# Two-layer transformer on one core: opening in one block, early reload of projection weights, SiLU read from PSUM

## Chip, cores and metric

The kernel runs on one core of a Trainium2 chip. The metric is the device time of one execution in microseconds (us). Before the change it is 2622.77 us, the median of three runs (2617.27 to 2623.25).

## What is computed

Two transformer layers on x of 2 batches by 1024 tokens by 128 channels, all in 32-bit floats. Cut to what the change touches:

```python
mod = (_silu(L0_c) @ L0_wmod).reshape(...)          # sa, ca, ga, sb, cb, gb; the same for L1
h = _layernorm(x) * (1 + ca) + sa
x = x + ga * _L0_attn_ref(h, ...)                   # cosine attention, 16 heads, scale exp(min(logit_scale, log 100)), bias b_out
h = _layernorm(x) * (1 + cb) + sb
x = x + gb * _L0_ffn_ref(h, ...)                    # 8 experts, top 2
h = _layernorm(x) * (1 + ca) + sa
x = x + ga * _L1_attn_ref(h, ...)                   # rotary attention; a small perceptron over the 16 heads refines the scores
h = _layernorm(x) * (1 + cb) + sb
# second expert layer: 32 experts, top 8, for each expert e
g = jnp.minimum(g, 7.0); u = jnp.clip(u, -7.0, 7.0)
h = jax.nn.silu(g) * u
out = sum over e of w[t, e] * (h @ down_proj[e].T)   # plus a shared expert
```

## The kernel before

The program is a row of blocks. In a block each engine has a list of its own (TensorE = PE, VectorE = DVE, ScalarE = ACT, GpSimd = POOL, SyncE = SP, which here issues nearly all DMAs), kept in order by semaphores that are written out by hand; at a block's end all engines meet. An engine executes its list in order, so a wait holds up everything behind it on that engine.

**The opening** is three blocks. `modulation` (L74) loads the condition vectors `cT`, the modulation weights `W`, then the bias row, X, `ident` and `tri`, forms SiLU of the condition on ACT and DVE, multiplies it on PE (L168, L171) and makes from the products the scale, shift and gates (L145 to L160). `layer_norm` (L178) then sums X (L204), centres it, squares it on ACT, sums the squares (L212, L214), takes the power -1/2 on POOL (L230), multiplies (L217), transposes on PE (L237) and scales and shifts out of PSUM on ACT and DVE (L248, L219); DVE adds the attention's bias into X at last (L223). SP meanwhile issues the projection weights `w_qkv`, `w_out` and `hscale` (L1782 to L1784). The third block (L1786 to L1823) zeroes three small tables, makes the attention's scale `hscale` and shift `room`, and writes zeros into the expert slots in device memory (L1801). After it `project_qkv` begins with a copy of 128 tokens on DVE (L440), on which PE's first matmul (L311) waits.

**The second attention** runs `project_qkv` and `refined_attention` for batch 0 and then for batch 1. One large tile, `arena`, holds the scores; during the projections its beginning holds the queries and, behind them, `w_qkv`, `cos` and `sin`. The attention overwrites these, so batch 1 loads them anew (L1860 to L1862), at the beginning of its own `project_qkv`, where PE waits for them:

```python
if load is not None:
    load(sp)                       # SP, in project_qkv of batch 1
...
pe.wait_ge(*weights)               # PE, ahead of the first matmul
```

In the attention, `work` (six slots of 128x1024) holds the perceptron's hidden values: DVE writes them (L1643), ACT applies GELU (L1569), PE reads them in the refining matmuls (L1510). `stage` (128x1024) and half of `xT` take the scores on their way to `arena` by DMA (L1632, L1469). Both are used up long before the end of a batch, when the last query tile goes through exponentials, transposes, values (L1536) and the output projection (L1544).

**The second expert layer** (`second_experts`, L1042) goes through 64 units: 16 pairs of experts times 4 groups of 512 tokens. In each unit PE makes gate and up products (L1146, L1148) into PSUM, two buffers each, and the down product of two units earlier (L1154). In between:

```python
DVE: g = min(Gp, 7)          # L1250, out of PSUM
ACT: a = Silu(g)             # L1198
DVE: u = clip(Up, -7, 7)     # L1254, out of PSUM
DVE: u = u * WB              # L1257, WB: the tokens' weights for the pair of experts
DVE: h = u * a               # L1265, read by PE's down product
```

PE's gate matmul of unit n waits until DVE has taken gate and up of unit n - 2 out of PSUM. WB is loaded by SP two pairs ahead (L1090).

Of the kernel before, what the change touches and what calls it, by code (L numbers as in the profile page):

```python
# [4 lines left out]

# [9 lines left out]
ALU = mybir.AluOpType  # L15
# [58 lines left out]
def modulation(core, X, ident, tri, ones, expo, mod, gate, rows):  # L74

    nc, ins = core.nc, core.ins
    cond_in, rest_in, ones_made, condT_ready, modulated, act_step, dve_step = core.signals(
        "cond_in rest_in ones_made condT_ready modulated act_step dve_step")  # L80
    core.clear_signals()
    LB = 2 * B
    with ExitStack() as c:
# [6 lines left out]
        t3 = sb("mod_t3", [P, LB * D])  # L90
        ps_m = core.psum(c, "mod_pm", 12 * B)
        ps_g = core.psum(c, "mod_pg", LB * D)
        block = c.enter_context(nc.Block())

        @block.sync
        def _(sp):
# [3 lines left out]
            for l, name in enumerate(("L0", "L1")):  # L100
                sp.dma_start(W[:, l, :], ins[name + "_wmod"]).then_inc(cond_in, 16)
            sp.dma_start(rows[:, 0, :], ins["L0_attn_b_out"].rearrange("(a d) -> a d", a=1).to_broadcast([P, D])).then_inc(rest_in, 16)
            sp.dma_start(X[:, :, :], ins["L0_attn_x"].rearrange("b (t p) d -> p (b t) d", p=P)).then_inc(rest_in, 16)
# [5 lines left out]
        def _(pool):  # L109
            nc.gpsimd.memset(ones[:, :], 1.0).then_inc(ones_made, 1)  # L110
            nc.gpsimd.memset(expo[:, :], -0.5).then_inc(ones_made, 1)
            pool.wait_ge(ones_made, 2)

# [4 lines left out]

        @block.vector
        def _(dve):  # L120
            count = 0

            def then(ins_):

                nonlocal count
                ins_.then_inc(dve_step, 1)
                count += 1
                dve.wait_ge(dve_step, count)

            dve.wait_ge(act_step, 1)
            then(nc.vector.tensor_scalar(e[:, :], e[:, :], 1.0, None, op0=ALU.add))
            then(nc.vector.reciprocal(e[:, :], e[:, :]))
            then(nc.vector.tensor_tensor(cT[:, :], cT[:, :], e[:, :], op=ALU.mult))
            nc.vector.tensor_copy(cb[:, :, :], cT[:, :].unsqueeze(2).to_broadcast([P, LB, P])).then_inc(condT_ready, 1)

            def push(x, g, a, size):

                nc.vector.tensor_scalar(a, x, 0.0, 2.0, op0=ALU.is_ge, op1=ALU.mult).then_inc(dve_step, 1)
                then(nc.vector.scalar_tensor_tensor(size, x, -1.0, g, op0=ALU.mult, op1=ALU.max))  # L140
                then(nc.vector.tensor_scalar(size, size, 0.25, None, op0=ALU.max))
                then(nc.vector.scalar_tensor_tensor(g, a, -1.0, size, op0=ALU.add, op1=ALU.mult))

            dve.wait_ge(modulated, 1)
            nc.vector.tensor_copy(mod[:, :, :, :], ps_m[:, :].rearrange("p (l k b) -> p l k b", l=2, b=B)).then_inc(dve_step, 1)  # L145
            count += 1
            flat = gate[:, :, :, :].rearrange("p l b d -> p (l b d)")
            then(nc.vector.tensor_copy(flat, ps_g[:, :]))
            for k in (1, 4):
                nc.vector.tensor_scalar(mod[:, :, k, :], mod[:, :, k, :], 1.0, None, op0=ALU.add).then_inc(dve_step, 1)  # L150
            count += 2
            for k in (2, 5):
                x = mod[:, :, k, :]
                count += 1
# [1752 lines left out]
```

## Time and profile before

| | us |
|---|---|
| median of three runs (lowest, highest) | 2622.77 (2617.27, 2623.25) |
| the profiled execution, its time | 2626.03 |
| its span, first to last instruction | 2624.1 |
| PE busy in the span | 2243.1 |
| DVE busy | 1718.1 |
| ACT busy | 1285.2 |
| POOL busy | 546.7 |

The profiled execution took 1.9 us more than its span and 3.3 us more than the median. Times in the rows below count from the span's start. Stages follow one another with all engines meeting in between, so busy shares over the whole span say little; a stage is read by its own timeline. Opening: 0 to 41.6 us. First attention: to about 735. First experts: to about 913. Second attention: 915.9 to 2388, batch 1 from 1658.4. Second experts with their layer norm: 2389 to the end; the 64 units from 2440.

### The profile page before, as it was taken

The numbers are of one execution on the slowest core, as the hardware profiler recorded it, in microseconds if no ns is written. First come the engines' busy times: TensorE is split into PE (matmuls) and PEld (weight loads), VectorE is DVE, ScalarE is ACT, GpSimd is POOL, SyncE is SP. The second block draws the span as 40 slices with busy tenths as digits, with TensorE's granted clock in tenths as the row PEclk, the third lists the DMA queues.
The fourth block names the chain that finished last, engine by engine and source line by source line (L and its number), as shares of the span: only waits on it lengthen the run. The fifth ranks groups of instructions, "written<-read, shape, count | busy, mean of one in ns | idle before, by whom it ended". The sixth has DMA issues, their size and how long they took to land. (4 is left out here: it accounts for less than half of the span.)

```text
span 2624.1 us, 38449 instructions
## 1 busy us (share of the span) xinstructions
PE 2243.1 (85%) x13813; PEld 1013.6 (39%) x13813; DVE 1718.1 (65%) x3276; ACT 1285.2 (49%) x2024; POOL 546.7 (21%) x727
## 2 busy tenths in 40 slices
PE   5999989999957587988879888878889788887998
PEld 3433334333256442433333423523333334235433
DVE  5677767777741365785756566457857566674898
ACT  3655436554423143675655637237646557373221
POOL 0000000000023453341313223343323233231000
PEclk9999999999968788998988989989989899898999
DMA  3000000000054225212223040142113130401443
GB/s 103 1 19 1 1 1 0 0 1 1 1 138 137 59 77 128 56 48 72 67 53 77 24 102 1 61 121 73 53 45 93 37 90 12 102 17 63 100 96 81
DMA packets 127022, 145.08 MB, mean 55 GB/s; under 512 B 20161, under 2 KB 97633, under 8 KB 124385
## 3 DMA queue, kind: packets, MB, share of 16 engines
q1 hardware_dynamic: 124800, 138.59, 20.1%
q0 software_dynamic: 2048, 4.20, 0.5%
q8 instruction: 107, 1.75, 0.3%
q14 instruction: 67, 0.54, 0.1%
HBM read 50.85 MB, written 20.59 MB: 27 GB/s over the span
## 5 line engine op out<-in xcount | busy, mean ns | idle before, releaser
L1569 ACT ACTIVATE work<-work 128x1024 f32<-128x1024 f32 (+24 forms) x304 | 280.8, 932 | 447.7 <-DVE work L1643 447.0
L1643 DVE TENSOR_TENSOR work<-ps,hid_tab 128x512 f32<-128x512 f32 (+30 forms) x768 | 353.7, 511 | 190.3 <-PE ps L1500 188.7
L1614 POOL TENSOR_TENSOR arena<-arena,score_tab 128x512 f32<-128x512 f32 (+27 forms) x384 | 360.8, 942 | 506.0 <-PE ps L1500 506.0
L1500 PE MATMUL ps<-arena,kron 64*128 64x512 f32 (+24 forms) x1216 | 328.6, 621 | 94.2 <-DMA arena<-xT 83.3
L565 ACT ACTIVATE ca_p<-ca_s,exp_shift 128x1024 f32<-128x1024 f32 x256 | 271.6, 1111 | 250.8 <-PE ca_s L508 250.7
L1510 PE MATMUL ps<-work,kron 128*64 128x512 f32 (+24 forms) x1216 | 306.2, 582 | 67.8 <-ACT work L1569 36.6
L577 DVE TENSOR_TENSOR ca_acc<-ca_acc,ca_p 128x1024 f32<-128x1024 f32 x192 | 233.1, 1214 | 72.1 <-ACT ca_p L565 65.1
L508 PE MATMUL ca_s<-qT,kT 64*128 64x512 f32 x1024 | 258.6, 624 | 3.9 <-PEq L66 3.6
L519 PE MATMUL ca_o<-ca_p,V 128*64 128x512 f32 x1024 | 247.5, 605 | 0.0
L1525 PE MATMUL ps<-ident,arena 128*128 128x128 f32 x1152 | 208.0, 305 | 22.3 <-ACT arena L1581 10.8
L1525 PEld LDWEIGHTS ps<-ident,arena 128*128 128x128 f32 x1152 | 131.8, 149 | 231.3 <-issue 183.9
L1653 DVE CUSTOM_DVE_ANT_0 arena<-ps,arena 128x512 f32<-128x512 f32 (+27 forms) x384 | 190.5, 512 | 35.1 <-PE ps L1510 34.0
L1581 ACT ACTIVATE arena<-ps 128x512 f32<-128x512 f32 (+3 forms) x384 | 169.9, 484 | 56.8 <-PE ps L1525 54.9
L1485 PE MATMUL ps<-kT,qs 64*32 64x512 f32 (+7 forms) x3072 | 173.7, 514 | 12.6 <-DVE stage L1632 6.9
L1573 ACT ACTIVATE arena<-arena,nmax 128x576 f32<-128x576 f32 (+47 forms) x256 | 183.0, 717 | 0.5
L1500 PEld LDWEIGHTS ps<-arena,kron 64*128 64x128 f32 x1216 | 99.0, 198 | 204.6 <-issue 118.9
L230 POOL TENSOR_TENSOR ln_v<-ln_v,expo 128x8 f32<-128x8 f32 x8 | 13.0, 1641 | 791.3 <-DVE ln_v L214 791.3
L1510 PEld LDWEIGHTS ps<-work,kron 128*64 128x64 f32 x1216 | 63.9, 139 | 266.5 <-ACT work L1569 134.4
L1632 DVE TENSOR_SCALAR stage<-ps 128x1024 f32<-128x1024 f32 (+7 forms) x96 | 87.5, 911 | 116.9 <-issue 59.9
L508 PEld LDWEIGHTS ca_s<-qT,kT 64*128 64x128 f32 x1024 | 89.8, 189 | 168.1 <-issue 88.9
L1536 PE MATMUL ps<-arena,V 128*64 128x128 f32 x2304 | 130.9, 273 | 3.9 <-ACT arena L1581 3.9
L1536 PEld LDWEIGHTS ps<-arena,V 128*64 128x64 f32 x2304 | 126.7, 137 | 16.3 <-issue 10.1
(255 smaller groups left out, 2862.0 us busy)
## 6 DMA issues: line engine op xcount, KB each, us to landing
arena<-stage SPq DMA_DIRECT2D x80, 256.0 KB, 3.7
arena<-xT SPq DMA_DIRECT2D x80, 256.0 KB, 3.7
wb<-expert_weights SPq DMA_DIRECT2D x32, 512.0 KB, 6.4
queries<-arena SPq DMA_DIRECT2D x16, 512.0 KB, 3.5
qs<-queries SPq DMA_DIRECT2D x14, 512.0 KB, 4.5
arena<-stage SPq DMA_DIRECT2D x16, 224.0 KB, 3.4
arena<-xT SPq DMA_DIRECT2D x16, 224.0 KB, 3.4
second_weights<-second SPq DMA_DIRECT2D x1, 3472.0 KB, 15.3
```

What stands on the lines that cost most here:

```text
L508: last = nc.tensor.matmul(S[n % 2][:, s * BANK:(s + 1) * BANK], kT[r, a, kb * P:(kb + 1) * P], qT[r, a, half * BANK:(half + 1) * BANK], st ...
L519: last = nc.tensor.matmul(O[g % 2][DH * s:DH * s + DH, :], V[:, kb, 2 * a + s, :], probs[n % RING][:, s * BANK:(s + 1) * BANK], start=(kb ...
L565: nc.scalar.activation(probs[n % RING][:, :], S[n % 2][:, :], ACT.Exp, bias=room[:, a:a + 1]).then_inc(exp_made, 1)
L577: nc.vector.tensor_tensor(acc[g % 2][:, :], before[:, :], probs[n % RING][:, :], op=ALU.add).then_inc(acc_step, 1)
L1500: last = nc.tensor.matmul(hp(m, a)[:, 0:groups * w].rearrange("p (g w) -> p g w", g=groups), kron1[half, :], F(n)[half, :, :], start=True, ...
L1510: last = nc.tensor.matmul(rp[64 * a:64 * a + 64, 0:w], kron2[:, 0:64], hs(n)[:, a * BANK:a * BANK + w], start=True, stop=True)
L1525: last = nc.tensor.transpose(z(t)[:, (c - c0) * P:(c - c0 + 1) * P], rows[:, g, at:at + P], ident[:, :])
L1536: last = nc.tensor.matmul(O(j // 4)[DH * (h % 2):DH * (h % 2) + DH, (j % 4) * P:(j % 4 + 1) * P], V[:, jb, h, :], heads[:, :, :, h // NP, ...
L1569: nc.scalar.activation(h2, h2, ACT.Gelu).then_inc(gelu_made, 1)
L1614: last = nc.gpsimd.tensor_tensor(f, f, score_tab[:, start:start + w], op=ALU.add)
L1643: last = nc.vector.tensor_tensor(hs(n)[:, a * BANK + i * w:a * BANK + i * w + w], hp(m, a)[:, i * w:i * w + w], hid_tab[:, start:start + w ...
L1653: last = nc.vector.tensor_tensor_reduce(out=f, in0=rp[:, i * w:i * w + w], in1=f, scale=1.0, scalar=2 * NEG, op0=ALU.add, op1=ALU.max, acc ...
```

## The change

Three separate parts.

1. `modulation`, the first `layer_norm` and the third block become one block, `opening`. X is issued ahead of the bias row; `hscale`, `w_qkv`, `w_out`, then `tri`, then the zeroing of the slots follow on SP. DVE zeroes the tables first, runs the layer norm as soon as X has landed, and makes scale and shift when the normalizing is done; the gates and the bias come last.
2. In the second attention `w_qkv` lies in `work`, `cos` and `sin` in `stage`; batch 1's loads are issued by SP at the end of batch 0's list of `refined_attention`. The projection's and the layer norm's temporary tiles lie in `arena`. All projections, those of the first attention too, have a wait for their weights on PE.
3. In the second experts ACT takes SiLU straight out of PSUM, and DVE caps the result at SiLU(7) while multiplying it with WB; SiLU's values at or below that cap are those of arguments up to 7.

The matmuls of the scores, tiles of 64 by 32, and the perceptron's are the same lines before and after.

```diff
+def opening(core, X, xT, ident, ..., hscale, room, tables, loads, slot_x, slots_zeroed):
...
         @block.sync
...
+            sp.dma_start(X[:, :, :], ...).then_inc(x_in, 16)
+            sp.dma_start(ident[:, :], ins["const_ident"]).then_inc(ident_in, 16)
             sp.dma_start(rows[:, 0, :], ...).then_inc(rest_in, 16)
-            sp.dma_start(X[:, :, :], ...).then_inc(rest_in, 16)
-            sp.dma_start(ident[:, :], ins["const_ident"]).then_inc(rest_in, 16)
+            sp.dma_start(hscale[:, :], ...).then_inc(rest_in, 16)
+            loads(sp)
             sp.dma_start(tri[:, :], ins["const_tri"]).then_inc(rest_in, 16)
-            sp.wait_ge(rest_in, 64)
+            sp.wait_ge(zero_made, 1)
+            for k in range(TOP0):
+                sp.dma_start(slot_x[k][0:HALF0, :]...).then_inc(slots_zeroed, 16)
+            sp.wait_ge(rest_in, 48)
...
         @block.vector
...
+            dve.wait_ge(rest_in, 48)
+            nc.vector.tensor_scalar(hscale[:, :], hscale[:, :], ..., op0=ALU.min).then_inc(clipped, 1)
+            for b in range(B):
+                dve.wait_ge(powered, b + 1)
+                nc.vector.tensor_tensor(xc[:, of(b), :], xc[:, of(b), :], wide(v, b), op=ALU.mult).then_inc(normed, 1)
...
 def project_qkv(...):
-                if load is not None:
-                    load(sp)
...
-            if layer == 1:
-                pe.wait_ge(*weights)
+            pe.wait_ge(*weights)
...
 def second_experts(...):
+    SILU_LIMIT = float(np.float32(LIMIT / (1.0 + math.exp(-LIMIT))))
...
-                    sp.wait_ge(u_scaled, (m - 1) * NJ)
+                    sp.wait_ge(g_scaled, (m - 1) * NJ)
...
-                    pe.wait_ge(g_cut, n - R + 1)
+                    pe.wait_ge(silu_made, n - R + 1)
                     pe.wait_ge(u_cut, n - R + 1)
...
-                act.wait_ge(g_cut, n + 1)
+                act.wait_ge(g_made, n + 1)
                 if n >= R:
-                    act.wait_ge(prod_made, n - R + 1)
-                nc.scalar.activation(a[n % R][:, :], g[n % R][:, :], ACT.Silu).then_inc(silu_made, 1)
+                    act.wait_ge(g_scaled, n - R + 1)
+                nc.scalar.activation(a[n % R][:, :], Gp[n % R][:, :], ACT.Silu).then_inc(silu_made, 1)
...
-                dve.wait_ge(g_made, n + 1)
-                nc.vector.tensor_scalar(g[n % R][:, :], Gp[n % R][:, :], LIMIT, None, op0=ALU.min).then_inc(g_cut, 1)
+                dve.wait_ge(silu_made, n + 1)
+                dve.wait_ge(wb_in[m % 2], 32 * (m // 2 + 1))
+                nc.vector.scalar_tensor_tensor(g[n % R][:, :], a[n % R][:, :], SILU_LIMIT, WB[m % 2][:, j * BANK:(j + 1) * BANK],
+                                               op0=ALU.min, op1=ALU.mult).then_inc(g_scaled, 1)
...
-                nc.vector.tensor_tensor(u[n % R][:, :], u[n % R][:, :], WB[m % 2][:, j * BANK:(j + 1) * BANK],
-                                        op=ALU.mult).then_inc(u_scaled, 1)
...
-                nc.vector.tensor_tensor(h[n % R][:, :], u[n % R][:, :], a[n % R][:, :], op=ALU.mult).then_inc(prod_made, 1)
+                nc.vector.tensor_tensor(h[n % R][:, :], u[n % R][:, :], g[n % R][:, :], op=ALU.mult).then_inc(prod_made, 1)
...
 def refined_attention(..., work, own, spare, reload=None):
+            if reload is not None:
+                sp.wait_ge(f_in[0], 32 * ((J + 1) // 2))
+                sp.wait_ge(r_made, U)
+                reload(sp)
...
-                w_qkv = arena[:, NP * N:NP * N + 3 * INNER]
+                w_qkv = work[:, 0:3, :].rearrange("p a n -> p (a n)")
+                cos, sin = (own[:, at:at + NT * DH // 2]... for at in (0, NT * DH // 2))
+                free = arena[:, NP * N:]
```

How the instructions move, at three places. First SP in the opening, in the kernel before (its three blocks are parted by the branches):

```order
L99 DMA mod_cT<-L_c 128x2x1 x2
L101 DMA mod_w<-L_wmod 128x768 x2
L102 DMA rows<-L_attn_b_out 128x128
L103 DMA X<-L_attn_x 128x16x128
L104 DMA ident<-const_ident 128x128
L105 DMA tri<-const_tri 128x128
L83 UNCONDITIONAL_BRANCH
```

and in the changed kernel:

```order
L105 DMA mod_cT<-L_c 128x2x1 x2
L107 DMA mod_w<-L_wmod 128x768 x2
L108 DMA X<-L_attn_x 128x16x128
L109 DMA ident<-const_ident 128x128
L110 DMA rows<-L_attn_b_out 128x128
L111 DMA hscale<-L_attn_logit_scale 128x16
L1854 DMA w_qkv<-L_attn_w_qkv 128x3072
L1855 DMA w_out<-L_attn_w_out 128x8x128
L113 DMA tri<-const_tri 128x128
L116 DMA slot_rows<-zero 128x20x128 x2
```

X moved ahead of one small DMA, and `tri` behind the weights. On DVE, in the same block of the changed kernel, around the normalizing (`mod` holds shift and scale, `exp_shift` is `room`):

```order
L197 TENSOR_REDUCE ln_v<-ln_sq 128x8
L199 TENSOR_SCALAR ln_v<-ln_v 128x8
L197 TENSOR_REDUCE ln_v<-ln_sq 128x8
L199 TENSOR_SCALAR ln_v<-ln_v 128x8
L202 TENSOR_SCALAR hscale<-hscale 128x16
L205 TENSOR_TENSOR ln_xc<-ln_xc,ln_v 128x1024 x2
L208 COPY mod<-mod_pm 128x24
L210 TENSOR_SCALAR mod<-mod 128x2x2 x2
L215 TENSOR_SCALAR xT<-ln_ps_37,mod 128x512
L220 TENSOR_TENSOR exp_shift<-hscale 128x8
```

The clipping of `hscale`, which stood in the third block, now stands in front of the normalizing (L205), and with it the wait for bias row, `hscale` and `tri`. SP at the end of batch 0 of the second attention, in the changed kernel (before, the last five DMAs stood behind the block's end, at L1860 to L1862):

```order
L1538 DMA arena<-stage 16x8x512 x2
L1538 DMA arena<-xT 16x8x512 x2
L1899 DMA work<-L_attn_w_qkv 128x1024 x3
L1900 DMA stage<-const_cos 128x256
L1901 DMA stage<-const_sin 128x256
L1497 UNCONDITIONAL_BRANCH
```

The reload moved in front of the block's end. On DVE at the first of the 64 units (`rk` and `w` belong to the router ahead of them), before:

```order
L1241 TENSOR_SCALAR rk<-rk 128x512
L1242 TENSOR_TENSOR w<-w,rk 128x512
L1250 TENSOR_SCALAR g<-gp 128x512
L1254 TENSOR_SCALAR u<-up 128x512
L1257 TENSOR_TENSOR u<-u,wb 128x512
L1265 TENSOR_TENSOR h<-u,a 128x512
```

and in the changed kernel:

```order
L1315 TENSOR_SCALAR rk<-rk 128x512
L1316 TENSOR_TENSOR w<-w,rk 128x512
L1325 SCALAR_TENSOR_TENSOR g<-a,wb 128x512
L1328 TENSOR_SCALAR u<-up 128x512
L1335 TENSOR_TENSOR h<-u,g 128x512
```

Four instructions a unit became three, and the first of them follows ACT.

## Rows read from the trace of the kernel before

**Rows 1.** Page, busy time by engine, share of the span, instructions

```profile
PE 2243.1 (85%) x13813; PEld 1013.6 (39%) x13813; DVE 1718.1 (65%) x3276; ACT 1285.2 (49%) x2024; POOL 546.7 (21%) x727
```

**Rows 2.** Timeline of the opening: start us, us, engine, line, operation [idle before <-releaser]

```profile
3.71 0.88 SPq L103 DMA_DIRECT2D X<-L_attn_x  x1
...
15.26 0.68 DVE L148 COPY gate<-mod_pg 128x512 f32<-128x512 f32 x1
...
20.04 0.29 DVE L160 TENSOR_TENSOR rows<-rows,gate 128x128 f32<-128x128 f32 x1
...
21.20 2.35 DVE L204 TENSOR_REDUCE ln_m<-X 128x8 f32<-128x1024 f32 x2 [0.87 <-PEq L66]
...
28.71 0.17 DVE L214 TENSOR_SCALAR ln_v<-ln_v 128x8 f32<-128x8 f32 x1
...
33.45 0.81 DVE L219 TENSOR_SCALAR xT<-ln_ps,mod 128x512 f32<-128x512 f32 x1 [1.32 <-PE ln_ps L237]
...
34.17 2.35 DVE L223 TENSOR_TENSOR X<-X,rows 128x1024 f32<-128x1024 f32 x2
...
38.10 0.17 DVE L1813 TENSOR_TENSOR exp_shift<-hscale 128x8 f32<-128x8 f32 x1 [0.28 <-ACT hscale L1823]
...
41.58 0.23 DVE L440 COPY qkv_x<-xT 128x128 f32<-128x128 f32 x1 [2.82 <-PEq L66]
```

**Rows 3.** DMA issues, 0 to 45 us: KB each, us from issue to landing

```profile
w_qkv<-L_attn_w_qkv SPq DMA_DIRECT2D x1, 1536.0 KB, 6.6
...
w_out<-L_attn_w_out SPq DMA_DIRECT2D x1, 512.0 KB, 7.3
...
tri<-const_tri SPq DMA_DIRECT2D x1, 64.0 KB, 4.0
...
X<-L_attn_x SPq DMA_DIRECT2D x1, 0.5 KB, 6.9
```

**Rows 4.** Timeline from the last refining matmuls of batch 0 into batch 1's projections

```profile
1624.21 1.08 PE L1510 MATMUL ps<-work,kron 128*64 128x512 f32 x4 [0.88 <-DVE mx L1653]
...
1654.92 2.05 PE L1544 MATMUL ps<-w_out,arena 128*128 128x128 f32 x16 [0.79 <-DVE arena L1681]
...
1658.42 0.23 DVE L440 COPY qkv_x<-xT 128x128 f32<-128x128 f32 x1 [0.79 <-PEq L66]
...
1665.48 3.78 PE L311 MATMUL qkv_u<-arena,qkv_x 128*128 128x512 f32 x4 [8.51 <-DMA arena<-const_sin]
...
1672.09 1.88 PE L311 MATMUL qkv_u<-arena,qkv_x 128*128 128x512 f32 x4
...
1676.64 4.69 POOL L303 TENSOR_TENSOR qkv_qk<-qkv_qk,qkv_sq 128x1024 f32<-128x1024 f32 x2 [2.50 <-DVE qkv_qk L435]
```

**Rows 5.** Windows there: us, busy PE PEld DVE ACT POOL, PEclk, DMA share, GB/s

```profile
1657.00:1659.00 2.00, 0.00 (x0) 0.00 (x0) 0.81 (x3) 0.00 (x0) 0.00 (x0) 1.00 0.00 0
...
1663.00:1665.00 2.00, 0.00 (x0) 0.00 (x0) 0.00 (x0) 0.00 (x0) 0.00 (x0) 0.50 0.81 309
```

**Rows 6.** Timeline of the second experts: units 0, 4, 8 and 63

```profile
2440.37 1.02 PE L1146 MATMUL gp<-xT,second 128*128 128x512 f32 x2
...
2443.13 0.69 DVE L1257 TENSOR_TENSOR u<-u,wb 128x512 f32<-128x512 f32 x1 [0.15 <-DMA wb<-expert_weights]
...
2448.96 1.02 PE L1146 MATMUL gp<-xT,second 128*128 128x512 f32 x2
...
2459.26 1.02 PE L1146 MATMUL gp<-xT,second 128*128 128x512 f32 x2
...
2604.92 1.10 PE L1146 MATMUL gp<-xT,second 128*128 128x512 f32 x2
...
2611.58 1.12 PE L1154 MATMUL y<-h,second 128*128 128x512 f32 x2 [1.52 <-DVE h L1265]
```

**Rows 7.** Groups by line: busy us, mean ns | idle before, releaser

```profile
L1186 ACT ACTIVATE a<-gp 128x512 f32<-128x512 f32 x8 | 4.8, 597 | 10.6 <-PE gp L1107 10.6
...
L142 DVE SCALAR_TENSOR_TENSOR gate<-mod_t,mod_t 128x512 f32<-128x512 f32 x1 | 0.7, 693 | 0.0
```

More of the change, by code:

```diff
@@ L6 @@
+import math
 from contextlib import ExitStack
@@ L69, in _, with opening @@
                 sp.sem_clear(range(nums[0], nums[-1] + 1))
[L74 removed]
+def opening(core, X, xT, ident, tri, ones, zero, expo, mod, gate, rows, hscale, room, tables, loads, slot_x, slots_zeroed):
     nc, ins = core.nc, core.ins
[L79 to L80 removed]
+    (cond_in, x_in, ident_in, rest_in, ones_made, zero_made, condT_ready, modulated, scale_made, act_step, dve_step, cleared, clipped, scaled,
+     summed, averaged, centered, squared, sq_summed, powered, normed, biased, xhatT, evac) = core.signals(
+        "cond_in x_in ident_in rest_in ones_made zero_made condT_ready modulated scale_made act_step dve_step cleared clipped scaled "
+        "summed averaged centered squared sq_summed powered normed biased xhatT evac")
     core.clear_signals()
@@ new lines, in _ @@
+            for b in range(B):
+                act.wait_ge(centered, b + 1)
+                nc.scalar.activation(sq[:, of(b), :], xc[:, of(b), :], ACT.Square).then_inc(squared, 1)
+            act.wait_ge(clipped, 1)
+            nc.scalar.activation(hscale[:, :], hscale[:, :], ACT.Exp).then_inc(scaled, 1)
+            act.wait_ge(scale_made, 1)
+            for i in (0, 1, 3):
+                act.wait_ge(xhatT, i + 1)
+                b = i * 4 // NT
+                nc.scalar.activation(xT[:, i * BANK:(i + 1) * BANK], ps[i][:, :], ACT.Identity,
+                                     scale=scale[:, b:b + 1], bias=shift[:, b:b + 1]).then_inc(evac, 1)
@@ L182, in layer_norm @@
+def layer_norm(core, X, xT, ident, expo, shift, scale, bias_row=None, loads=None, free=None):
     nc = core.nc
@@ L254, in project_qkv @@
 def project_qkv(core, layer, b, xT, w_qkv, qT, kT, V, ident, extra, q_dram=None,
-                load=None, weights=None, q_stored=None, qs=None):
+                weights=None, q_stored=None, qs=None, free=None):
     nc = core.nc
@@ L1281 @@
 ROW = N + P
+SLOTS = 6
 def lane(r, h):
@@ L1773, in program @@
             rows = sc("rows", [P, B, D])
-            modulation(core, X, ident, tri, ones, expo, mod, gate, rows)
             if "0" in stages:
@@ L1783, in load_weights @@
                     sp.dma_start(w_out[:, :, :], ins["L0_attn_w_out"].rearrange("(j p) d -> p j d", p=P)).then_inc(weights_in, 16)
-                    sp.dma_start(hscale[:, :], ins["L0_attn_logit_scale"].rearrange("h a c -> (a c) h").to_broadcast([P, H])).then_inc(weights_in, 16)
-                layer_norm(core, X, xT, ident, expo, mod[:, 0, 0, :], mod[:, 0, 1, :], rows, load_weights)
+                opening(core, X, xT, ident, tri, ones, zero, expo, mod, gate, rows, hscale, room, (kron1, kron2, w1k), load_weights,
+                        slot_x, slots_zeroed)
```

203 lines of the change are left out of this document (109 added, 94 removed).

## The prediction

> **What bounds the kernel now.** I read the page first: PE is busy 85% of the span, DVE 65%, ACT 49% [rows 1]. These shares mix stages with different limits, and the change touches three of them, so each is read by its own timeline, the DMA view beside it, and the windows for TensorE's clock.
>
> In the opening no engine is the limit; it is a chain. DVE ends the gates at 20.04 + 0.29 = 20.3 us, sums X only at 21.20, scales the last transposed tile at 33.45, adds the bias until 36.5, and reaches the first projection's copy (L440) at 41.58 [rows 2]. X was issued at 3.71 and landed 6.9 later, at 10.6 [rows 2, 3]: for 10.6 us DVE had its input and was not yet at it, first waiting for the modulation matmuls, then making gates.
>
> At the start of batch 1 of the second attention the chain is a DMA. The token copy runs at 1658.42, PE's last work before it began at 1654.92 and took 2.05, and the first projection starts at 1665.48, after 8.51 us idle put down to `const_sin`, the last of the reloads [rows 4].
>
> In the 64 units of the second experts PE and DVE are close. Between units 4 and 8 the gate matmuls start (2459.26 - 2448.96) / 4 = 2.575 us apart; from unit 8 to unit 63 it is (2604.92 - 2459.26) / 55 = 2.648 [rows 6]. PE's six half matmuls give the first number. The second is DVE's: four instructions of about 0.69 each, of which consecutive ones overlap a little. PE ran ahead until its two buffers were used up, then followed DVE.
>
> **Part 1, the opening.** Removed: two block ends and the wait of the layer norm for the gates. Moved: X one small DMA earlier; it shares the DMA engines with the modulation weights, so I let it land at 10.3 instead of 10.6. DVE's small work ahead of it (three table clears, SiLU of the condition) lies in the wait for X and costs nothing; without that cover it would be about 2 us. From the sum of X to the end of DVE's scaling is 33.45 + 0.81 - 21.20 = 13.1 us [rows 2]. This chain stays; scale and shift are made while PE transposes, inside the 1.32 us that DVE waited there [rows 2]. Behind it DVE now does in series what used to lie elsewhere: the room, four instructions of 0.17 with a wait each, 0.8; gate copy to bias rows, 15.26 to 20.33, 5.1; the bias into X, 2.35 [rows 2]: together 8.2. A block's start costs 0.79 to 0.87 [rows 2, 4], taken as 0.9. So the first copy comes at 10.3 + 13.1 + 8.2 + 0.9 = 32.5 instead of 41.58: **9.1 us less**.
>
> A wait is added: DVE, before it normalizes, waits for bias row, `hscale` and `tri`; behind it stand the normalizing, PE's transposes and ACT's scaling, all of the chain. DVE gets there 28.71 + 0.17 - 21.20 = 7.7 after its start, at 18.0. `tri` is issued behind the weights, at about 11: with the 4.0 us that `tri` itself took it lands at 15, with the 7.3 of `w_out` at 18.3 [rows 3]. If `w_out`'s time and then `tri`'s run in full after X has landed, it is 10.3 + 7.3 + 4.0 = 21.6. So the stall is between 0 and 3.6; I take 0, since two of the three ways give none to speak of. A gain is excluded. The slot writes, also moved onto SP's queue here, stand behind `tri`, and nobody in this block waits for their landing.
>
> **Part 2, the reload.** SP issues the five loads once batch 0's last refining matmul has read `work`; it begins at 1624.21 and takes 1.08 [rows 4]. In place the loads took from 1658.4 to 1665.5, 7.1 us; started at 1625.4 they land by 1632.5, 26 us before they are needed, at a time when the score transfers are over. The copy ends at 1658.65, so PE starts at about 1658.75 instead of 1665.48: 6.7. A second piece comes with it. After the long idle PE's clock stood at 0.50, its 1.2 GHz, in the window 1663 to 1665; in 1657 to 1659, with PE already idle, it was still 1.00, 2.4 GHz [rows 5]. Accordingly four projection matmuls took 3.78 at 1665.48 and 1.88 at 1672.09 [rows 4]. With 1.8 us of idleness instead of 8.5 I expect full speed from the start: queries and values then need 2 x 1.9 = 3.8 instead of 1672.09 - 1665.48 = 6.6, so the keys come 2.8 earlier. It isn't swallowed: POOL's rotation of the keys, at 1676.64, follows them, and the next tile's projection follows POOL. **6.7 + 2.8 = 9.5 us less**; 6.7 if the clock is low, 9.9 at most. The new places of temporaries and weights cost nothing: same shapes, same engines. The weight wait put into the first attention is covered by a landing more than 10 us earlier.
>
> **Part 3, the experts.** DVE loses one of four instructions a unit, the minimum out of PSUM. The joined cap and product has the price of L142, 0.693 for the same shape; SiLU out of PSUM that of L1186, 0.597 [rows 7]. DVE then needs about 2.1 a unit, and PE's 2.575 binds. The start loses a little: the first WB lands at 2443.13 [rows 6], which now holds up the clip behind it, so unit 2 starts at 2443.13 + 0.69 + 0.68 = about 2444.5. Unit 63 follows at 2444.5 + 61 x 2.575 = 2601.6. Its chain is 1.1 for the gate product, 0.6 SiLU, then 0.69, 0.68 and 0.69 on DVE, so the last down product starts at about 2605.5 instead of 2611.58 [rows 6]: **6.1 us less**. If the spacing stayed at 2.648, 61 units would take 4.4 longer and 1.7 would be left; 8 at most, if the first WB were no obstacle and the tail shorter.
>
> **Sum.** 9.1 + 9.5 + 6.1 = 24.7. The profiled execution took 2626.0, so 2601.3 by its scale; it was 3.3 above the median of the runs, 2622.8, and against that the sum gives **2598 us**.
>
> **Rivals.** (a) A stall in the opening: DVE waits for `tri` behind the weights. For: it is the only load of the chain that moved back. Against: 7.7 us of work lie ahead. At 3.6 us the time is 2602. Chance 0.15.
> (b) No gain in the units' spacing: some wait that I don't see keeps 2.648, leaving 1.7: 2602. For: PE now waits for ACT too. Against: ACT is done about 1.7 after the gate product starts, and PE needs it 5.15 after. Chance 0.10.
> (c) The change doesn't do what it says: the reload waits for something of the batch's end, and the opening is held until its weights and `tri` are in. Then 9.5 goes, and 5 or so of the 9.1: 2598 + 14.5, about 2613, which a measurement can hardly tell from no change, the bound being 0.3%, 8 us. For it speaks only that both need SP's list to run ahead of the others. Chance 0.05.
> (d) Slower: the buffers of the units. A gate buffer comes free after the product (1.1), SiLU (0.6) and, for up, joined product and clip (1.4): 3.1, against two units, 5.15. Beyond 5.15 each further us costs half a us a unit, 32 in all. To outweigh the 18.6 of the other parts and the 8 of the bound the chain must take over 6.1, SiLU some 3 us longer than its row; at 6.5 it would be 3.25 a unit, 39 more than now, some 2642. Against: the same SiLU out of PSUM ran at 0.597 beside PE's matmuls. Chance 0.03.
>
> **How the numbers follow.** The forecast has 0.67. The terms' ends are 5.5 and 10, 6.7 and 9.9, 1.7 and 8: together 13.9 to 27.9, so 2608.9 to 2594.9; the three runs reach 5.5 below their median, so the range is **2589 to 2609**. It holds (a), (b) and the forecast, save for ends that meet. Faster by over 0.3% means under 2615: forecast, (a) and (b), 0.92; within 0.3%: (c), 0.05; slower: (d), 0.03.
>
> **What would show it.** Opening: first sum on DVE at about 10.3, first copy at 32.5; an idle row of DVE ahead of the `hscale` clip is the stall. Reload: L311 of batch 1 right behind its token copy, four matmuls in 1.9 and not 3.8. Units: gate matmuls 2.575 apart throughout, DVE with gaps put down to ACT, the last down product some 165 us after the first gate product, where it was 171.2. It is wrong if the sum of X does not start early, if the projection still waits for a DMA, or if DVE or ACT still ends PE's waits in the units.

## The result, and the profile after

The changed kernel takes 2588.46 us, the median of four runs (2585.24 to 2591.02), against 2620.02 for the kernel before: a ratio of 0.9883, 95% interval 0.9864 to 0.9901. That is faster, by 31.6 us between the medians, where 24.7 was predicted. The median lies half a us below the low end of the range (2589); of the difference to the forecast of 2598, 2.8 us are that the kernel before ran at 2620.02 here and not at 2622.77. The interval says 26 to 36 us less, so 24.7 is outside it. Five later runs on another occasion gave 2592.84, inside the range, and a ratio of 0.9902 (0.9888 to 0.9916), so 22 to 29 us, with 24.7 inside. The profiled execution after took 2588.12 us.

The page's busy times after the change, to be set beside [rows 1]:

```profile
PE 2219.5 (86%) x13813; PEld 1010.3 (39%) x13813; DVE 1679.4 (65%) x3212; ACT 1281.8 (50%) x2024; POOL 546.2 (21%) x727
```

DVE has 64 instructions less, one a unit. PE has exactly as many matmuls as before, and yet is busy 23.6 us less: its matmuls ran at the higher clock more often (mean granted clock 0.938 in this profile, 0.930 in that of the kernel before). That is not only in the places that were changed, as the experiments show.

**The opening**, its timeline after the change (beside [rows 2]):

```profile
3.24 0.87 SPq L108 DMA_DIRECT2D X<-L_attn_x  x1
...
11.04 2.35 DVE L189 TENSOR_REDUCE ln_m<-X 128x8 f32<-128x1024 f32 x2 [3.29 <-DMA X<-L_attn_x]
...
18.64 0.17 DVE L202 TENSOR_SCALAR hscale<-hscale 128x16 f32<-128x16 f32 x1
...
23.43 0.81 DVE L215 TENSOR_SCALAR xT<-ln_ps,mod 128x512 f32<-128x512 f32 x1 [1.01 <-PE ln_ps L162]
24.16 0.16 DVE L220 TENSOR_TENSOR exp_shift<-hscale 128x8 f32<-128x8 f32 x1
...
29.93 2.36 DVE L243 TENSOR_TENSOR X<-X,rows 128x1024 f32<-128x1024 f32 x2
...
32.97 0.23 DVE L512 COPY qkv_x<-xT 128x128 f32<-128x128 f32 x1 [0.68 <-PEq L67]
```

DVE's wait for X now ends at 11.04, where before it got to X at 21.20. The clip of `hscale` at 18.64 stands behind the new wait, and has no idle time ahead of it: no stall. The first copy comes at 32.97 in place of 41.58. DMA issues from 0 to 60 us (KB each, us from issue to landing), beside [rows 3]:

```profile
w_qkv<-L_attn_w_qkv SPq DMA_DIRECT2D x1, 1536.0 KB, 8.1
...
w_out<-L_attn_w_out SPq DMA_DIRECT2D x1, 512.0 KB, 9.2
...
tri<-const_tri SPq DMA_DIRECT2D x1, 64.0 KB, 8.9
...
X<-L_attn_x SPq DMA_DIRECT2D x1, 0.5 KB, 7.8
```

SP began the issue of `w_out` at 8.93 and of `tri` at 9.40, so `w_out` was there at 18.1 and `tri` at 18.3: the 64 KB landed just behind the 2 MB, and 0.3 us ahead of the instruction that waits for them.

**The reload**, from its issue to the projections of batch 1 (beside [rows 4]):

```profile
1604.98 1.29 SPq L1899 DMA_DIRECT2D work<-L_attn_w_qkv  x3
...
1637.75 0.23 DVE L512 COPY qkv_x<-xT 128x128 f32<-128x128 f32 x1 [0.80 <-PEq L67]
...
1638.08 1.96 PE L384 MATMUL qkv_u<-work,qkv_x 128*128 128x512 f32 x4 [1.78 <-DVE qkv_x L512]
...
1641.58 1.88 PE L384 MATMUL qkv_u<-work,qkv_x 128*128 128x512 f32 x4
...
1642.57 2.34 POOL L376 TENSOR_TENSOR arena<-arena 128x1024 f32<-128x1024 f32 x1 [45.22 <-DVE arena L507]
1643.50 1.49 DVE L512 COPY qkv_x<-xT 128x128 f32<-128x128 f32 x1 [1.01 <-PE qkv_u L384]
...
1650.13 0.59 SPq L366 DMA_DIRECT2D queries<-arena  x1
```

PE waits for the token copy and no longer for a DMA, and the first four matmuls take 1.96 in place of 3.78. Unforeseen is the second token copy: 1.49 us where such a copy takes 0.23, and it ends with POOL's sum, at 1642.57 + 2.34 = 1644.91. In the kernel before, that second copy and the first store of queries stand at:

```profile
1674.01 0.23 DVE L440 COPY qkv_x<-xT 128x128 f32<-128x128 f32 x1 [2.29 <-PE qkv_u L311]
...
1679.37 0.59 SPq L293 DMA_DIRECT2D queries<-arena  x1
```

From the first copy to the first store of queries the kernel before needed 1679.37 - 1658.42 = 20.95 us, this one 12.38.

**The second experts**, at their beginning, in the middle and at the end (beside [rows 6]):

```profile
2408.33 1.02 PE L1220 MATMUL gp<-xT,second 128*128 128x512 f32 x2
...
2411.44 0.69 DVE L1325 SCALAR_TENSOR_TENSOR g<-a,wb 128x512 f32<-128x512 f32 x1 [15.27 <-DMA wb<-expert_weights]
...
2412.88 1.10 PE L1220 MATMUL gp<-xT,second 128*128 128x512 f32 x2 [0.95 <-DVE u L1328]
...
2430.98 1.02 PE L1220 MATMUL gp<-xT,second 128*128 128x512 f32 x2
...
2432.67 0.69 DVE L1325 SCALAR_TENSOR_TENSOR g<-a,wb 128x512 f32<-128x512 f32 x1 [0.56 <-ACT a L1272]
...
2433.55 1.02 PE L1220 MATMUL gp<-xT,second 128*128 128x512 f32 x2
...
2573.79 1.12 PE L1228 MATMUL y<-h,second 128*128 128x512 f32 x2 [0.17 <-DVE h L1335]
```

Gate matmuls stand 2.57 us apart, DVE waits 0.56 us a unit for ACT, and the last down product starts 165.46 us after the first gate product, where it was 171.21 [rows 6].

So the three stretches gave 41.58 - 32.97 = 8.61, 20.95 - 12.38 = 8.57 and 171.21 - 165.46 = 5.75: 22.9 us. The rest up to 31.6 lay elsewhere. Two theories were open. **T1**: the three stretches add up, and the rest is a difference between executions of the same code. **T2**: the change also shortens stages that it doesn't touch, by its new places in SBUF, or by what it does to the clock.

### The profile page after: what moved, and what is told of

It reads as the page before. It is cut to its first block and busy times, and to the rows that moved or that the text cites. A ratio compares the mean times of both kernels' runs of the same rounds, so it can differ in the third digit from the quotient of the medians.

```text
span 2586.3 us, 38217 instructions
## 1 busy us (share of the span) xinstructions
PE 2219.5 (86%) x13813; PEld 1010.3 (39%) x13813; DVE 1679.4 (65%) x3212; ACT 1281.8 (50%) x2024; POOL 546.2 (21%) x727
```

## The experiments

In all of them the stretches are measured on one profile each, and the whole by the ratio to the kernel before, which ran beside them.

### One part at a time

`e1_opening`: the new opening alone. `e2_reload`: the early reload alone, with its places. `e3_experts`: the new second experts alone. `e4_places`: the reload's places, with the load issued where it was. The edits of the first three are the parts of the change's diff, each on the kernel before. The words in brackets in their expectations are not exact: `e1_opening` has no SiLU out of PSUM in the experts, `e2_reload` issues the load at the end of batch 0's list, as the change does, and `e3_experts` holds part 3 of the change and nothing else. The edit of the last, against `e2_reload`:

```diff
             def _(sp):
+                if load is not None:
+                    load(sp)
                 for t in range(NT):
                     sp.wait_ge(qT_out, 2 * t + 2)
...
-                                      None if b else load_weights)
```

> Only the opening is changed (one block, SiLU out of PSUM, bias rows behind the gates); the reload before batch 1 and the second experts stand as before. The theory that the three parts add: the first token copy falls 8 to 9 us earlier and nothing behind it moves by itself, so the time is 8 to 10 us under the kernel before (about 2611 where the kernel before takes 2620). The rival that the start time or the new places also speed up stages whose code is unchanged: 12 us or more. The rival that the gain of the opening is given back later (a wait further on takes it): under 4 us.

> Only the reload of the projection weights is changed (issued ahead of the layer norm of batch 1, with the temporaries of that block in the free tile); opening and second experts as before. The theory that the parts add: 8 to 10 us under the kernel before, of which 6.7 is the wait for the weights and 2 to 3 the clock in the first projection of batch 1; the stages behind it as long as before. The rival that the new places of the layer norm and the earlier clock also speed up other stages: 13 us or more, with stretches behind the first queries store of batch 1 shorter by several us.

> Only the second experts are changed (scores in eight tiles, their order on the engines); opening and reload as before. The theory that the parts add: the last down product 165.5 us after the first gate product in place of 171.2, so 5.5 to 6.5 us under the kernel before. The rival that the experts brought more than their own stretch shows (a load or a wait ahead of them also went): 9 us or more, with the stretch from the layer norm to the first gate product shorter than before.

> The places that the changed reload uses (temporaries of the layer norm in the free tile, weights in the other), but the load is issued where it was before, at the beginning of the projection of batch 1. The theory that the parts add: the places alone do nothing, the 6.7 us wait for the weights is there again, and the time is within 2 us of the kernel before. The rival that the places speed up stages whose code is unchanged: 4 us or more under it, although the wait is there.

Measured: `e1_opening` 0.9955 (0.9935 to 0.9975), 11.8 us less by the ratio; `e2_reload` 0.9953 (0.9935 to 0.9972), 12.3 less; `e3_experts` 0.9976 (0.9962 to 0.9990), 6.3 less; `e4_places` 0.9997 (0.9986 to 1.0008). The first projection of batch 1 in `e2_reload`, on PE:

```profile
1650.67 1.95 PE L313 MATMUL qkv_u<-work,qkv_x 128*128 128x512 f32 x4 [1.77 <-DVE qkv_x L441]
```

and in `e4_places`:

```profile
1662.21 3.78 PE L315 MATMUL qkv_u<-work,qkv_x 128*128 128x512 f32 x4 [8.45 <-DMA stage<-const_sin]
1665.78 3.18 PE L323 MATMUL qkv_v<-work,qkv_x 128*128 128x512 f32 x4
```

What follows: the three parts add up as far as the runs can tell; their ratios multiply to 0.9884, the change's own is 0.9883, and each part is known to within 4 to 5 us. The places alone give nothing clear of the noise (by the interval, at most 3.7 us): with them the wait and the low clock are there as before, and that half of T2 falls. The opening and the reload each came out some 3 us above their stretch, within their intervals, which is too little to call.

### The changed kernel again, and started later or earlier

`after_again` is the changed kernel itself. `delayed` puts dead work into its opening:

```diff
+            dve.wait_ge(xhatT, 4)
+            for n in range(4):
+                then(nc.vector.tensor_tensor(xc[:, of(n % 2), :], X[:, of(n % 2), :], wide(m, n % 2), op=ALU.subtract))
             for b in range(B):
                 nc.vector.tensor_tensor(X[:, of(b), :], X[:, of(b), :], rows[:, b, :]...
```

`late_gates` takes out of the opening what DVE does there behind the gates' copy, 16 instructions, and puts them between the accumulations of batch 0's cosine attention (temporaries in a part of `oT` that is written last):

```diff
-            def push(x, g, a, size):
...
             for n, (g, kb) in enumerate(steps):
                 if kb:
                     accumulate(n)
+                if n % 4 == 2 and jobs:
+                    jobs.pop(0)()
```

> The changed kernel once more, unaltered. By the theory that only the three stretches became shorter (8.6 in the opening, 10.0 in batch 1 of refined attention, 6.2 in the second experts by the profiles) it is 24.8 us under the kernel before, and the first four runs of it, 31.6 under, were on the low side; more runs then give a ratio between 0.989 and 0.992. By the theory that the three parts together also shorten stages whose code is unchanged, the ratio is 0.988 or lower again.

> The changed kernel with four more subtractions of 128x1024 on DVE ahead of the sum of the bias rows in the opening (they write a tile that nothing reads any more), each about 1.2 us: everything behind the opening starts 4.7 us later. If stretches only add up, the time is 4 to 6 us over the changed kernel of the same call. If the time of the later stages depends on where the program stands against something that runs by the clock on the wall (the theory that the extra 7 us is such a shift), it differs from that by several us, either way.

> The changed kernel, whose DVE work on gates and bias rows behind the copy of the gates out of PSUM (6.6 us from the copy's end to the end of the last sum in the profile after) moves out of the opening, one instruction every fourth step, into the steps of batch 0 of cosine attention. If DVE has room there, the first token copy comes 6.6 us sooner and the time is 5 to 7 us under the changed kernel. If DVE sets the pace of those steps, its 6.4 us are paid there and the time is that of the changed kernel.

Measured: `after_again` 2592.84 us, 0.9902 (0.9888 to 0.9916); `delayed` 2597.87, 0.9914 (0.9901 to 0.9927); `late_gates` 2584.37, 0.9870 (0.9853 to 0.9886). DVE in the opening of `late_gates`, the gates' copy and then at once the block's end and the token copy:

```profile
25.31 0.69 DVE L225 COPY gate<-mod_pg 128x512 f32<-128x512 f32 x1
26.89 0.23 DVE L493 COPY qkv_x<-xT 128x128 f32<-128x128 f32 x1 [0.89 <-PEq L67]
```

What follows: 4.8 us more in the opening (first copy at 38.55, against 33.74 in `after_again`) cost 5.0 between the medians, and 6.9 us less gave 8.5. Within the few us that these runs can tell, a shift of the start goes through to the end one to one; the remainder isn't a matter of when the program starts. And `late_gates` is faster than the changed kernel that ran beside it: DVE's 6 us, which the prediction left in series in the opening, are hidden in the attention; from first copy to batch 1's first copy that profile takes 348.8 us, and `after_again` 348.8 too.

### The clock behind the wait

Is the reload's second piece, the clock, a price of the wait? `busy_wait` leaves the kernel before as it is but lets PE multiply while it waits:

```diff
             if layer == 1:
+                if b:
+                    for n in range(14):
+                        nc.tensor.matmul(Z[:, 0:BANK], ident[:, :], xT[:, N:N + BANK], start=True, stop=True)
                 pe.wait_ge(*weights)
```

> The kernel before with 14 matmuls of 128x512 on PE (into a PSUM tile whose content is overwritten before it is read) ahead of the wait for the weights of batch 1; 0.43 us each at the full clock, so PE is busy for about 6 of the 8.5 us in which it waited. The prediction's reading that 2.8 us of the reload's cost are the lower granted clock behind the wait: the first projection of batch 1 takes 1.9 us per four matmuls at once (3.8 and 3.2 before), and the stretch from the token copy to the first queries store is 2 to 3 us shorter than the 20.95 of the kernel before, with the wait itself as long. The rival that the clock falls all the same, or that the matmuls delay the weights: no change or some us slower.

`busy_wait_7` is the same with `range(7)`.

> The kernel before with 7 calls of a 128x512 matmul on PE ahead of the wait for the weights of batch 1. In the run with 14 calls each call took 0.87 us and left two records, not 0.43 and one, so that they went on for 12.25 us, past the weights, and the stretch from the token copy to the queries store grew from 20.95 to 24.07 us; behind them the projection went at 1.88 us per four matmuls, and the second token copy took 1.49 us. Seven calls take 6.1 us and are over before the weights land. If the lower clock behind the wait is what the prediction made it, that stretch is now 1.8 to 2.0 us shorter than 20.95 (3.1 by the clock, less 1.26 for the longer copy), near 19.0, and the whole between 0 and 3 us under the kernel before. The rival that such a wait costs no clock: 20.95 again.

Measured: `busy_wait` 1.0021 (1.0011 to 1.0030), slower; `busy_wait_7` 1.0000 (0.9986 to 1.0014). PE in `busy_wait`, dead matmuls and first projection:

```profile
1653.88 12.25 PE L336 MATMUL qkv_z<-xT,ident 128*128 128x512 f32 x28 [1.45 <-PEq L66]
...
1665.98 1.88 PE L311 MATMUL qkv_u<-arena,qkv_x 128*128 128x512 f32 x4
1667.69 1.88 PE L319 MATMUL qkv_v<-arena,qkv_x 128*128 128x512 f32 x4
```

and in `busy_wait_7`:

```profile
1651.19 6.25 PE L336 MATMUL qkv_z<-xT,ident 128*128 128x512 f32 x14 [1.45 <-PEq L66]
...
1659.63 2.82 PE L311 MATMUL qkv_u<-arena,qkv_x 128*128 128x512 f32 x4 [2.19 <-DMA arena<-const_sin]
...
1662.24 2.79 PE L319 MATMUL qkv_v<-arena,qkv_x 128*128 128x512 f32 x4
```

The first was mispriced: each of the 14 is two matmuls of 0.43 on PE, so they went on to 1666.13, while the last of the weights landed at 1662.10, and what the clock gave was paid by the wait. But it shows the point: with no idleness ahead, 1.88 per four matmuls at once, against 3.78 [rows 4] and 3.20 in the kernel before. The second missed its expectation: 21.37 us from copy to queries store, not 19.0. The weights landed later than before (PE started 8.44 us behind the token copy, not 7.06), and although PE had only 2.19 us of idleness, the clock fell all the same, in the midst of the first four matmuls: the granted clock is 1.00 (2.4 GHz) from 1659.6 to 1660.6 and 0.50 (1.2 GHz) from 1660.7 to 1662.2. So the low clock goes with the idleness: none ahead, no loss; 8.51 us, 3.78 and 3.20; 2.19 us, 2.82 and 2.79. But the changed kernel had 1.78 us of idleness at this place and lost nothing (1.96 and 1.88). What decides on a short gap, these runs don't show.

### Who sets the spacing of the units

To the changed kernel, in each of the 64 units, one more ACT operation ahead of SiLU (`silu_twice`), or one more DVE operation ahead of the clip (`clip_twice`):

```diff
+                act.wait_ge(spare_made, n)
+                nc.scalar.activation(spare[:, :], xT[:, 0:BANK], ACT.Silu).then_inc(spare_made, 1)
                 nc.scalar.activation(a[n % R][:, :], Gp[n % R][:, :], ACT.Silu).then_inc(silu_made, 1)
...
+                dve.wait_ge(spare_made, n)
+                nc.vector.tensor_tensor(spare[:, :], xT[:, 0:BANK], xT[:, BANK:2 * BANK], op=ALU.mult).then_inc(spare_made, 1)
                 nc.vector.tensor_scalar(u[n % R][:, :], Up[n % R][:, :], LIMIT, -LIMIT, ...
```

> The changed kernel with one more activation of 128x512 on ACT (into a tile that nothing reads) ahead of the SiLU of each of the 64 units: SiLU's result comes 0.5 to 0.6 us later in every unit. If PE sets the spacing of the units, as the prediction has it, with time to spare in the chain of the gate buffers, they stand 2.575 apart as before and the time is that of the changed kernel within 2 us. By the rival in which that chain decides, 64 times 0.5 us or more: 30 us over it.

> The changed kernel with one more DVE product of 128x512 (into a tile that nothing reads) ahead of the clip of each of the 64 units, about 0.6 us by the spacing of its neighbours. DVE works 2.02 of the 2.575 us of a unit in the profile after, so if PE binds with 0.55 us to spare, DVE just becomes the bound again, at about 2.62 to 2.70 us: 3 to 8 us over the changed kernel. If DVE were the bound still, 64 times 0.6: 38 us over it.

Measured: `silu_twice` 2588.37 us, 0.9898 (0.9882 to 0.9915); `clip_twice` 2593.66, 0.9907 (0.9891 to 0.9922). Neither can be told from `after_again`, 0.9902. One unit of `silu_twice`:

```profile
2430.52 1.02 PE L1222 MATMUL gp<-xT,second 128*128 128x512 f32 x2
...
2431.58 0.63 ACT L1275 ACTIVATE spare<-xT 128x512 f32<-128x512 f32 x1 [1.46 <-PE gp L1222]
2432.11 0.58 ACT L1276 ACTIVATE a<-gp 128x512 f32<-128x512 f32 x1
...
2433.09 1.02 PE L1222 MATMUL gp<-xT,second 128*128 128x512 f32 x2
```

and of `clip_twice`:

```profile
2429.98 1.02 PE L1222 MATMUL gp<-xT,second 128*128 128x512 f32 x2
2430.18 0.68 DVE L1327 SCALAR_TENSOR_TENSOR g<-a,wb 128x512 f32<-128x512 f32 x1
2430.78 0.68 DVE L1331 TENSOR_TENSOR spare<-xT 128x512 f32<-128x512 f32 x1
...
2432.55 1.02 PE L1222 MATMUL gp<-xT,second 128*128 128x512 f32 x2
2432.71 0.69 DVE L1327 SCALAR_TENSOR_TENSOR g<-a,wb 128x512 f32<-128x512 f32 x1
```

What follows: PE binds, and its 2.57 us a unit stay with half a us more in ACT's chain and with half a us more on DVE. The expectation of 3 to 8 us for `clip_twice` was wrong: DVE, without any wait in this stretch, needs 2432.71 - 2430.18 = 2.53 a unit, just under PE's 2.57. Over all the units the last down product starts 165.88 and 166.57 us after the first gate product (165.46 before these additions). Rival (d) would have needed 3 us more in the chain; half a us isn't felt, and no run tried more.

### What held the token copy

`late_gates_max` is `late_gates` with another operation for the copy:

```diff
-                nc.vector.tensor_copy(xs[:, :], xT[:, bass.ts(t + b * NT, P)]).then_inc(x_copied, 1)
+                at = bass.ts(t + b * NT, P)
+                nc.vector.tensor_tensor(xs[:, :], xT[:, at], xT[:, at], op=ALU.max).then_inc(x_copied, 1)
```

> The kernel of late_gates, and in the projections the token copy on DVE is not a copy but the maximum of a tile with itself, an operation with two inputs that gives the same numbers. In the profiles so far the plain copy of 128x128 takes 0.23 us, but 1.49 where it starts while POOL's sum of 128x1024 runs, and it then ends with that sum. If that hold is one of the plain copy alone, the second copy of batch 1 takes 0.3 us now, and the stretch from first copy to queries store 11.2 in place of 12.38; the whole is 1 to 2 us under late_gates, less than the runs can tell. If any DVE operation on SBUF tiles is held, it takes 1.4 us or more again.

Measured: 2585.47 us, 0.9867 (0.9851 to 0.9882), the time of `late_gates`. POOL's sum and the second token copy of batch 1:

```profile
1639.50 2.34 POOL L357 TENSOR_TENSOR arena<-arena 128x1024 f32<-128x1024 f32 x1 [45.59 <-DVE arena L488]
1640.43 1.55 DVE L494 TENSOR_TENSOR qkv_x<-xT 128x128 f32<-128x128 f32 x1 [1.01 <-PE qkv_u L365]
```

### Where the rest lies

The stretches of fourteen profiles, one execution each, in us: the first copy; from there to batch 1's token copy in the second attention; to the first queries store of batch 1; to the store of the experts' weights; to the output's store.

| | first copy | to batch 1 | to queries | to weights | to output |
|---|---|---|---|---|---|
| before | 41.58 | 1616.84 | 20.95 | 754.05 | 185.19 |
| e1_opening | 32.68 | 1612.69 | 20.94 | 754.02 | 185.38 |
| e3_experts | 41.53 | 1608.05 | 20.86 | 754.02 | 179.10 |
| e4_places | 41.35 | 1613.85 | 20.90 | 753.91 | 185.32 |
| busy_wait | 41.38 | 1612.50 | 24.07 | 754.51 | 185.49 |
| busy_wait_7 | 41.55 | 1609.64 | 21.37 | 756.66 | 185.55 |
| e2_reload | 41.47 | 1608.88 | 12.38 | 751.96 | 185.81 |
| after | 32.97 | 1604.78 | 12.38 | 751.24 | 179.45 |
| after_again | 33.74 | 1607.17 | 12.38 | 748.23 | 179.67 |
| delayed | 38.55 | 1608.64 | 12.38 | 755.64 | 179.36 |
| silu_twice | 33.16 | 1604.27 | 12.39 | 751.19 | 179.88 |
| clip_twice | 33.70 | 1607.39 | 12.38 | 751.55 | 180.55 |
| late_gates | 26.89 | 1603.81 | 12.37 | 751.66 | 179.12 |
| late_gates_max | 26.94 | 1607.67 | 12.50 | 751.36 | 179.25 |

The first, third and last columns are the edits. The third and the last repeat within some tenths (`clip_twice` apart, by 1 us), the first, with the opening as changed, within 1.1 us: X landed at 10.7 to 11.8 us. The second is 1600 us of work of which the edits change no more than some places in SBUF, the reload's issue at its end, and in `late_gates` DVE's added work; it differs by 13 us, and kernels without the early reload even differ by 8.8 among themselves. Yet the mean of the six without it is 1612.3, and of the eight with it 1606.6. Part of this lies in the first experts with their layer norm (736.44 to 915.92 in the kernel before, 179.5 us): 175.5 to 177.3 us in seven of the eight profiles with the new opening, 177.1 to 180.5 in the six without. With one execution each, and no edit in that stage, this is a lead and not a cause. The fourth, the refined attention of batch 1 up to the weights, is the code that T2 would need: without the early reload it takes 754.0 in four of six profiles, with it 751.2 to 752.0 in six of eight. What such a step is can be seen in one place. The same wait for a DMA in the kernel before and in `after_again`, on PE, then the windows around it (us, busy time of PE, PEld, DVE, ACT, POOL, PEclk, DMA share, GB/s). Before:

```profile
1959.42 1.33 PE L1500 MATMUL ps<-arena,kron 64*128 64x288 f32 x4 [3.27 <-DMA arena<-xT]
1960.68 1.97 PE L1510 MATMUL ps<-work,kron 128*64 128x512 f32 x4
```

```profile
1945.93:1966.84 20.91, 16.24 (x120) 5.75 (x120) 12.37 (x28) 7.30 (x13) 5.24 (x9) 0.84 0.15 39
```

`after_again`:

```profile
1929.03 0.76 PE L1573 MATMUL ps<-arena,kron 64*128 64x288 f32 x4 [3.19 <-DMA arena<-xT]
1929.71 1.08 PE L1583 MATMUL ps<-work,kron 128*64 128x512 f32 x4
```

```profile
1916.07:1933.75 17.68, 14.49 (x122) 5.23 (x120) 11.44 (x28) 7.19 (x13) 5.21 (x9) 0.97 0.17 46
```

PE idles 3.2 us in both. In the one the granted clock falls, and the four matmuls behind it take 1.97; in the other it doesn't, and they take 1.08. The stretch is 3.2 us longer for it. `delayed`, with the same code there, fell as the kernel before did (20.85), while `e1_opening`, without the reload, mostly did not (18.71). Over all fourteen profiles the stretch takes 20.8 to 21.0 us in five, at a granted clock of 0.84, and 17.7 to 19.1 in nine, at 0.89 to 1.00. Both kinds are found with the early reload (`e2_reload` 20.96, `after` 18.13) and without it (`e4_places` 20.90, `e3_experts` 18.29).

So 22.9 us are the three stretches, which the edits explain. Between the two profiles, of the kernel before and after, the spans differ by 37.8 us: those 22.9, 2.8 in the fourth column and 12.1 in the second. The runs show less of a rest, 3 us by the ratio of `after_again` and 9 between the medians of the first four. The fourth column's means, 754.5 without the early reload and 751.6 with it, are 2.9 us of it. The rest lies in stages without an edit; the one place looked at differs by the clock. That the edits tip such falls of the clock, by what they do to the time at which PE meets each wait, is argued and not shown: the profiles show that the falls differ from execution to execution, and by how much. T1 holds for the three stretches; whether the rest is chance (T1) or follows from the edits (T2) stays open.

## Why the prediction was right, point by point

**Opening, 9.1 predicted, 8.61 measured.** The chain was as read: 23.43 + 0.81 - 11.04 = 13.2 from X's sum to the end of the scaling (13.1), then 32.29 - 24.16 = 8.1 in series (8.2), and 0.68 for the block (0.9). The mis-sized term is X: issued 0.47 us sooner, it took 7.8 us to land where it took 6.9 [rows 3], and was there at 11.04, not 10.3. The projection weights now follow right behind it, and before they came much later; whether they slow it wasn't tried. X landed latest, at 11.80 in `after_again`, where the weights were issued latest, at 9.55 and not 8.45.

**The stall, rival (a).** It did not come, but the cover was thin: `tri` landed at 18.3, the instruction that waits for it stands at 18.64. Of the three ways to reckon it, the one with `w_out`'s time gave 18.3 too, but by luck: it had `tri` issued at 11 and 7.3 us under way, and it was issued at 9.40 and took 8.9. The prediction overlooked a row of the kernel before, a small load issued right behind these weights, at 22.00:

```profile
hscale<-L_attn_logit_scale SPq DMA_DIRECT2D x1, 8.0 KB, 7.4
```

It landed at 29.4, just behind `w_out` at 21.52 + 7.3 = 28.8; so `tri` was to be expected at 11 + 7.4 = 18.4, not at 15. The Trainium skill, DMA: Bandwidth & Descriptors, section "Queues, rings and completion order", states that each DMA engine takes the descriptors of a ring in their order, and that a later one may write its data before an earlier one, while its semaphore increment lands only behind every earlier write of that DMA engine. The trace agrees: `tri` counted as landed 0.2 us behind `w_out` and did not pass the weights. The term nearer 8 us that the prediction drew from this order did not come about by a stall, because the 2 MB were through by 18.1.

**Reload, 9.5 predicted, 8.57 measured.** The wait went as foreseen: PE starts 0.33 us behind the token copy in place of 7.06, 6.7. The mis-sized term is "2.8 for the clock". From the first matmul to the end of the second token copy it was 8.76 us before and 6.91 after, so 1.85. The clock gave more than was put down: the keys' matmuls start 6.6 us behind the first ones before [rows 4], and 1641.58 - 1638.08 = 3.5 after, 3.1 less. But the hold of the copy by POOL's sum took 1.26 back. It was to be read beforehand: in batch 0 of the kernel before, where PE also starts without a wait for a DMA, the second copy takes 1.49 us:

```profile
938.24 1.49 DVE L440 COPY qkv_x<-xT 128x128 f32<-128x128 f32 x1 [1.01 <-PE qkv_u L311]
```

Another 2.9 us, by the means of the fourth column, stand in the refined attention behind the stretch; the prediction had nothing of that.

**Experts, 6.1 predicted, 5.75 measured.** Spacing 2.575, PE the bound, DVE waiting for ACT: as predicted, and `silu_twice` and `clip_twice` show half a us of room on either engine. Unit 2 starts 4.55 us after unit 0, and not 4.1: the mis-sized term is the start, where DVE began with the first WB at 2411.44, 3.1 us after the first gate product, and not 2.8. The tail's pieces add up to 3.76 us, which gives 2605.3 and not "about 2605.5"; 3.76 is what it took. Rivals (b) and (d) are out.

**The sum, 24.7 predicted.** The three stretches gave 22.9, the runs 25.7 (by the ratio) and 31.6. Each term came out a little below its forecast, and a rest of 3 to 9 us that no term holds came on top; that the sum of later runs is so near 24.7 is partly luck. The upper ends of the range were what let a gain near 30 in; a term for the stages without an edit is missing, and that is the prediction's gap. Rival (c), the reload and the opening held back, is out by the row at 1604.98, right behind the last refining matmul of batch 0, and by the first copy at 32.97.

## What to carry to other kernels

Moving a load ahead by one stage paid twice here, by the wait and by the clock behind the wait (6.7 and 3.1 us); read what comes early then, since an instruction that was in step may now meet another engine's, as the token copy met POOL's sum and gave 1.26 us back. Where a serial tail of small instructions ends a block, look for a later block whose engine has gaps: 6 us of DVE work vanished in the attention's, and the first copy came 6.9 us sooner. Before explaining a remainder of a few us, look at how much a stretch without any edit differs between two executions.

## What the runs showed of the hardware

- A DVE operation on SBUF alone (a copy, or a maximum of two inputs) that started beside POOL's sum of 128x1024 ended with that sum: up to 1.49 and 1.55 us in place of 0.23 and 0.29. DVE's products with one input in PSUM, 128x512, went on at 0.68 beside the same sums (14 of them wholly inside a sum in the profile after, the first of batch 1 at 1647.84).
- The granted clock can fall after PE has resumed: in `busy_wait_7` the matmuls behind a gap of 2.19 us began at the full clock (1.00 until 1660.6) and were slower before the first four were done (0.50 at 1660.7).
- Nearly the same idleness of PE at the same place (3.27 and 3.19 us) cost a fall of the clock in one execution and none in another: 20.91 and 17.68 us for the stretch.
